# Another order for the three projections inside a turn of the second and third attention

### What does this kernel compute?

```python
def _L1_xattn_ref(q, k, v, mask, Wq, bq, Wk, bk, Wv, bv, Wo, bo):
    # H = 16 heads of 8
    qh = _split_heads(q @ Wq.T + bq)
    kh = _split_heads(k @ Wk.T + bk)
    vh = _split_heads(v @ Wv.T + bv)
    scores = jnp.einsum('bhqd,bhkd->bhqk', qh, kh) * scale
    scores = jnp.where(mask == 0, jnp.float32(-1000000000.0), scores)
    probs = jax.nn.softmax(scores, axis=-1)
    attn = jnp.einsum('bhqk,bhkd->bhqd', probs, vh)
    concat = attn.transpose(0, 2, 1, 3).reshape(q.shape[0], q.shape[1], E)
    return concat @ Wo.T + bo
...
x = x + jnp.tanh(g_xattn[1]) * _L1_xattn_ref(_layernorm(x, axis=-1), ctx_1024, ctx_1024, mask_1x1xSxS2_if1, ...)
x = x + jnp.tanh(g_ffn[1]) * _L1_ffn_ref(_layernorm(x, axis=-1), ...)
x = x + jnp.tanh(g_xattn[2]) * _L2_xattn_ref(_layernorm(x, axis=-1), ctx_1024, ctx_1024, mask_BxS2_if1, ...)
x = x + jnp.tanh(g_ffn[2]) * _L2_ffn_ref(_layernorm(x, axis=-1), L2_ffn_weight, L2_ffn_bias)
```

### What does the change do?

In the second and third attention the queries' projection of chunk u+1 (TensorE) and its copy (ScalarE) move from the second quarter to the end of the first, and the values' projection and copy move from the end of the first quarter to the end of the third. The keys stay in the second. The counts of the two semaphores that all three share (q_ps, q_ev) are renumbered by a new function, and whoever waits for a use asks it, the wait of the context's load (through v_ready) included. The order of the sync engine's own issues stays as it was.

```diff
--- before.py
+++ after.py
@@ -43,6 +43,7 @@
 QUSES = [5, 3, 3, 3]
 WATT = [(0, 1, 2, 3), (0, 1, 2, 3), (0, 4, 5, 1), (0, 2, 3, 4)]
 ATT = [0, 1, 3, 4]
+SHIFTED = (1, 2)
 FFP = {1: 2}
 LNB = [0, CHUNKS, 2 * CHUNKS, 3 * CHUNKS + 1, 4 * CHUNKS + 1]
 
@@ -272,10 +273,19 @@
             if lay == 0:
                 e.wait_ge(v_ok, val(i, u, 1, 1))
             else:
-                e.wait_ge(q_ev, val(i, u, QUSES[lay], qbase(lay) + 2))
+                e.wait_ge(q_ev, q_count(lay, "v", i, u))
 
         def qbase(lay):
             return CHUNKS * sum(QUSES[:lay])
+
+        def q_count(lay, use, i, u):
+
+            if lay not in SHIFTED:
+                return val(i, u, QUSES[lay], qbase(lay) + {"k": 1, "v": 2, "q": QUSES[lay]}[use])
+            edge = {("k", 0): 1, ("v", 0): 2, ("q", 0): 3, ("k", 1): 4, ("v", CHUNKS - 1): 3 * CHUNKS}
+            if i is None and (use, u) in edge:
+                return qbase(lay) + edge[(use, u)]
+            return val(i, u, 3, qbase(lay) + {"k": 0, "q": 2, "v": 4}[use])
 
         def ahead(u, s, by):
 
@@ -347,7 +357,7 @@
                 if lay == 0:
                     sp.wait_ge(kt_ok, val(i, u, 1, 1))
                 else:
-                    sp.wait_ge(q_ev, val(i, u, QUSES[lay], qbase(lay) + 1))
+                    sp.wait_ge(q_ev, q_count(lay, "k", i, u))
                 if lay == 0 and i is None and u < 2:
                     sp.wait_ge(kexp_z, u + 1)
                 if lay > 0 and i is None and u == 0:
@@ -827,7 +837,7 @@
 
             def q_use(lay, i, u, j, dst, done=None, **kw):
 
-                e.wait_ge(q_ps, val(i, u, QUSES[lay], qbase(lay) + j + 1))
+                e.wait_ge(q_ps, val(i, u, 5, j + 1) if lay == 0 else q_count(lay, "k" if j == 0 else "q", i, u))
                 ins = e.activation(dst, (psY if lay == 0 and j in (1, 3) else psQ)[:, :], ACT.Identity, **kw)
                 ins.then_inc(q_ev, 1)
                 return ins
@@ -860,7 +870,7 @@
                     e.wait_ge(kt_ok, val(i, u, 1, 1))
                     q_use(lay, i, u, 3, kv_rot[:, :])
                     return
-                e.wait_ge(q_ps, val(i, u, 3, qbase(lay) + 2))
+                e.wait_ge(q_ps, q_count(lay, "v", i, u))
                 if i is not None or u >= 2:
                     e.wait_ge(pv_ps, val(i, u - 1, LT, K0 + lay * TILES))
                 elif u == 0:
@@ -977,8 +987,6 @@
 
                 def turn(i, u):
                     for s in range(LT):
-                        if s == 1:
-                            q_out(lay, i, u + 1)
                         if s == 3 and (i is not None or u + 2 < CHUNKS):
                             xt(ATT[lay], i, u + 2)
                         if s == 2 and (i is not None or u > 0):
@@ -986,9 +994,11 @@
                         p_high(lay, i, *ahead(u, s, 1))
                         exps(lay, i, *ahead(u, s, 2))
                         if s == 0:
-                            v_out(lay, i, u + 1)
+                            q_out(lay, i, u + 1)
                         if s == 1:
                             k_out(lay, i, u + 2)
+                        if s == 2:
+                            v_out(lay, i, u + 1)
                         if s % 2 == 1:
                             heads_out(lay, i, u, s // 2)
 
@@ -1030,8 +1040,6 @@
                     inside = u < CHUNKS
                     quantised = 3 <= u < CHUNKS + 3
                     for s in range(LT):
-                        if s == 1 and inside:
-                            q_out(lay, i, u + 1)
                         if s == 3 and u + 2 < CHUNKS:
                             xt(ATT[lay], i, u + 2)
                         if s == 2 and u == CHUNKS:
@@ -1042,9 +1050,11 @@
                             p_high(lay, i, *ahead(u, s, 1))
                             exps(lay, i, *ahead(u, s, 2))
                         if s == 0 and inside:
-                            v_out(lay, i, u + 1)
+                            q_out(lay, i, u + 1)
                         if s == 1 and inside:
                             k_out(lay, i, u + 2)
+                        if s == 2 and inside:
+                            v_out(lay, i, u + 1)
                         if s == 2 and quantised:
                             to16(i, u)
                         if s % 2 == 1 and inside:
@@ -1311,7 +1321,9 @@
                     return
                 e.wait_ge(ctx_in[u % 2], ctx_count(lay, i, u))
                 for j, w in enumerate((1, 4) if lay == 0 else WATT[lay][1:2]):
-                    if j == 0:
+                    if lay in SHIFTED and u > 0:
+                        e.wait_ge(q_ev, q_count(lay, "q", i, u - 1))
+                    elif j == 0:
                         q_free(lay, i, u, 0)
                     e.matmul((psY if j else psQ)[:, :], w_att[:, w, :], ctxT[:, u % 2, :], start=True, stop=True).then_inc(q_ps, 1)
 
@@ -1319,7 +1331,10 @@
                 if past(i, u):
                     return
                 for j, w in enumerate((2, 5) if lay == 0 else WATT[lay][2:3]):
-                    q_free(lay, i, u, j + 1 if lay == 0 else -1)
+                    if lay in SHIFTED and u > 0:
+                        e.wait_ge(q_ev, q_count(lay, "v", i, u - 1))
+                    else:
+                        q_free(lay, i, u, j + 1 if lay == 0 else 0 if u == 0 else -1)
                     for t in range(2 * LT):
                         for par in range(2):
                             m = e.matmul((psY if j or lay else psQ)[64 * par:64 * par + 64, t * SEQ:(t + 1) * SEQ], ctxT[:, u % 2, t * SEQ:(t + 1) * SEQ],
@@ -1330,7 +1345,10 @@
                 if past(i, u):
                     return
                 e.wait_ge(xt_sb, val(i, u, 1, LNB[ATT[lay]] + 1))
-                q_free(lay, i, u, 3 if lay == 0 else 1)
+                if lay in SHIFTED:
+                    e.wait_ge(q_ev, q_count(lay, "k", i, u))
+                else:
+                    q_free(lay, i, u, 3 if lay == 0 else 1)
                 e.matmul(psQ[:, :], w_att[:, 0, :], xT[:, u % 2, :], start=True, stop=True).then_inc(q_ps, 1)
 
             def scores(lay, i, u, s):
@@ -1339,7 +1357,7 @@
                 b = u % 2
                 if s == 0:
                     e.wait_ge(kexp_in, val(i, u, 16 * H, 16 * H * (lay * CHUNKS + 1)))
-                    e.wait_ge(q_ev, val(i, u, QUSES[lay], qbase(lay) + QUSES[lay]))
+                    e.wait_ge(q_ev, q_count(lay, "q", i, u))
 
                 e.wait_ge(s_sub, val(i, u, LT, K0 + lay * TILES + s))
                 masked = lay in (1, 2)
@@ -1452,16 +1470,16 @@
                 def turn(i, u):
                     for s in range(LT):
                         scores(lay, i, *ahead(u, s, 2))
-                        if s == 1:
-                            q_proj(lay, i, u + 1)
                         if s == 3 and (i is not None or u + 2 < CHUNKS):
                             ln_t(ATT[lay], i, u + 2)
                         p_turn(lay, i, *ahead(u, s, 1))
                         weigh(lay, i, u, s)
                         if s == 0:
-                            v_proj(lay, i, u + 1)
+                            q_proj(lay, i, u + 1)
                         if s == 1:
                             k_proj(lay, i, u + 2)
+                        if s == 2:
+                            v_proj(lay, i, u + 1)
                         if s == 3 and (i is not None or u > 0):
                             out_proj(lay, i, u - 1)
 
@@ -1490,7 +1508,7 @@
                         e.wait_ge(q_ev, qbase(lay + 1) + 3)
                     e.wait_ge(FQ["q16"], val(i, u, 1, -2))
                     if i is not None or u + 2 < CHUNKS:
-                        e.wait_ge(q_ev, val(i, u + 2, QUSES[lay], qbase(lay) + 1))
+                        e.wait_ge(q_ev, q_count(lay, "k", i, u + 2))
                     else:
                         e.wait_ge(q_ev, qbase(lay + 1))
                     for t in range(LT):
@@ -1513,10 +1531,6 @@
                     for s in range(LT):
                         if inside:
                             scores(lay, i, *ahead(u, s, 2))
-                        if s == 1 and inside and u >= 4:
-                            e.wait_ge(FQ["y16"], val(i, u, 1, -3))
-                        if s == 1 and inside:
-                            q_proj(lay, i, u + 1)
                         if s == 1 and quantised:
                             turn_x(i, u)
                         if s == 2 and u == CHUNKS:
@@ -1528,10 +1542,14 @@
                         if inside:
                             p_turn(lay, i, *ahead(u, s, 1))
                             weigh(lay, i, u, s)
+                        if s == 0 and inside and u >= 4:
+                            e.wait_ge(FQ["y16"], val(i, u, 1, -3))
                         if s == 0 and inside:
-                            v_proj(lay, i, u + 1)
+                            q_proj(lay, i, u + 1)
                         if s == 1 and inside:
```

(2 more changed lines are left out.)

### What did one profiled run look like?

How to read it: one execution, slowest core, us unless ns; L and a number is a source line. 1 busy time by engine, 2 the same in 40 slices (tenths; PEclk the granted TensorE clock), 3 DMA queues, 4 the chain that set the end, 5 groups by cost and what they waited for, 6 DMA issues and landing times. The chain is left out here.

```text
span 2706.5 us, 65883 instructions
## 1 busy us (share of the span) xinstructions
PE 2268.0 (84%) x23798; PEld 1652.3 (61%) x23798; DVE 1557.2 (58%) x4193; ACT 1409.6 (52%) x2147; POOL 963.0 (36%) x1041
## 2 busy tenths in 40 slices
PE   5888774899996999789999998999778887189993
PEld 3555553699984555567777774555545554078982
DVE  5788886544444887622222225899768998323333
ACT  4666652333333777644545445777656675044441
POOL 4447775444443221100000000122111466734555
PEclk8998995999998999989999998999889999589996
DMA  3322222266662444356000001333222333167777
GB/s 107 100 83 81 82 84 85 92 210 205 208 194 76 125 123 114 121 228 298 17 0 0 0 0 44 105 98 100 85 59 76 101 109 101 51 196 217 222 223 235
DMA packets 180687, 315.05 MB, mean 116 GB/s; under 512 B 27985, under 2 KB 102745, under 8 KB 179482
## 3 DMA queue, kind: packets, MB, share of 16 engines
q1 hardware_dynamic: 116658, 152.24, 19.6%
q10 hardware_dynamic: 46528, 123.96, 14.0%
q0 software_dynamic: 17280, 35.95, 3.9%
HBM read 221.60 MB, written 112.59 MB: 123 GB/s over the span
## 5 line engine op out<-in xcount | busy, mean ns | idle before, releaser
L1876 DVE TENSOR_REDUCE mx<-psS 128x16 f32<-128x1024 f32 x256 | 312.5, 1221 | 180.9 <-PE psS L1361 177.1
L781 POOL DMA_INDIRECT yg<-ysb,yidx x284 | 275.7, 971 | 339.0 <-DVE ysb L2336 153.3
L1372 PEld LDWEIGHTS psT<-ident,work 128*128 128x128 f32 x2048 | 237.8, 147 | 170.4 <-ACT work L901 95.0
L1361 PE MATMUL psS<-kexp,qT 64*64 64x512 f32 x2048 | 283.9, 624 | 57.4 <-DVE work L1878 41.9
L909 ACT ACTIVATE work<-psT 128x1024 f32<-128x1024 f32 x256 | 261.0, 1020 | 112.5 <-PE psT L1372 111.9
L1372 PE MATMUL psT<-ident,work 128*128 128x128 f32 x2048 | 287.2, 285 | 37.6 <-ACT work L901 17.6
L1878 DVE TENSOR_TENSOR work<-psS,mx 128x1024 f32<-128x1024 f32 x256 | 313.4, 1224 | 8.8
L901 ACT ACTIVATE work<-work 128x1024 f32<-128x1024 f32 x256 | 269.6, 1053 | 87.2 <-DVE work L1878 82.1
L568 POOL TENSOR_TENSOR ve<-mv,eps 128x4 f32<-128x4 f32 x81 | 16.4, 202 | 818.8 <-DVE mv L1810 818.2
L1730 PEld LDWEIGHTS psY<-w_ffn,work 128*128 128x128 f32 x1988 | 244.3, 192 | 13.7 <-DVE work L2313 4.4
L1730 PE MATMUL psY<-w_ffn,work 128*128 128x128 f32 x1988 | 245.6, 275 | 4.8 <-DVE ysb L2336 3.2
(11 more groups left out here) (259 smaller groups left out, 4264.5 us busy)
## 6 DMA issues: line engine op xcount, KB each, us to landing
w_ffn<-in_wmoe ACTq DMA_DIRECT2D x71, 578.0 KB, 4.1
w_ffn<-in_wmoe ACTq DMA_DIRECT2D x71, 576.0 KB, 3.8
xg<-in_pads SPq DMA_DIRECT2D x8, 4356.0 KB
rawd<-raw ACTq DMA_DIRECT2D x64, 512.0 KB
vsum<-rawd SPq DMA_DIRECT2D x128, 256.0 KB
xin<-xg SPq DMA_DIRECT2D x142, 132.0 KB
ctxT<-in_ctxT SPq DMA_DIRECT2D x64, 256.0 KB, 5.1
kexp<-kT SPq DMA_DIRECT2D x1016, 16.0 KB
```

Of the source, the lines that this page charges most:

```text
L781: e.indirect_dma_start(out=yg, out_offset=bass.IndirectOffsetOnAxis(ap=yidx[:, b, t:t + 1], axis=0), in_=ysb[:, b, t, :], in_offset=None, ...
L1361: m = e.matmul(psS[64 * half:64 * half + 64, 512 * k:512 * k + 512], qT[64 * k:64 * k + 64, b, c:c + SEQ], kexp[64 * k:64 * k + 64, b, :, ...
L1372: m = e.transpose(psT[:, r * P:(r + 1) * P], sc[:, s % 2, 2 * r:2 * r + 2, :].rearrange("p a b -> p (a b)"), ident[:, :])
L1876: e.tensor_reduce(mx[:, :], src, AX, ALU.max).then_inc(s_max, 1)
```

### How long did it take before?

| | |
|---|---|
| time, median of 3 (lowest to highest) | 2701.94 us (2701.33 to 2712.09) |
| the profiled execution's own time | 2708.47 us |
| its span | 2706.5 us, mean granted TensorE clock 0.93 |
| PE / PEld busy | 2268.0 us (84%) / 1652.3 us (61%) |
| DVE busy | 1557.2 us (58%) |
| ACT busy | 1409.6 us (52%) |
| POOL busy | 963.0 us (36%) |
| second attention, 1000 to 1100 us from the start: PE, DVE, ACT busy | 91.93, 80.41, 73.33 us |
| third attention, 1700 to 1900 us: PE, DVE, ACT busy | 182.69, 183.56, 154.28 us |

### What happened to the run time?

| | before | after |
|---|---|---|
| time, median of 8 | 2706.96 us (2701.33 to 2713.91) | 2835.59 us (2827.49 to 2844.57) |
| span of the profiled execution | 2706.5 us | 2827.2 us |
| mean granted TensorE clock | 0.93 | 0.91 |
| VectorE idle ahead of the maximum | 180.9 us | 296.8 us |

The account below looks back on a forecast made before the run. The prediction took the sync engine's issues to decide: a loop of 22.6 us plus about 1 us, 23.6 instead of 17.9 us a turn, so 26 x 5.7 = 148 us added, giving 2850 us (range 2800 to 2890).

Parts of the forecast that it names:

- The loop's terms: Parts of one turn, from context issue through key issues, heads and inverse to values' copy: 22.6 us, with gaps 23.6 us.
- the time from the issue of the heads' load to the inverse: Part of the turn from the sync engine's heads' load to the inverse, put at 6.9 us.
- All other terms: Rest of the turn: context issue 0.5, key issues 10.8, inverse to end of exponentials 3.15, values' copy 1.2 us.
- The two attentions taken as alike: Third attention taken to be like the second: 13 turns in each, 5.7 us more a turn, 148 us together.
- The link that was named too narrowly: Key transfers delay the next heads' load on the sync engine, which ScalarE needs before the next values' copy; 23.6 us a turn.
- The gain of the emptier second quarter: One projection fewer in the second quarter cuts VectorE's 0.98 us wait at the third's start, saving 0.5 to 0.8 us a turn.
- the case in which the loop doesn't bind: Sync engine has slack for the late context load; 0.55 us saved over 32 turns, 2684 us; chance of faster 0.05.

### Why was the prediction right, and where its terms were off?

**The outcome and its cause.** The prediction was 2850 us, slower; measured were 2835.59 us, slower by 4.75% (4.55% to 4.96%). The main cause is that the moved values' copy releases the context load late, and that other issues stand behind this load on the sync engine. The engine issues, one behind the other, the context load, the 16 key transfers (11 us) and the heads' load. The context load waits for the values' copy, because it writes over the context that the values' projection reads. Once that copy was moved to the third quarter, behind ScalarE's inverse and exponentials, the 11 us of key issues came behind it and the next inverse came behind them: a loop of 22.3 us a turn in the second attention and 22.9 us in the third, where turns had 17.6 and 18.0 us in the mean. Two runs show it from both sides. With all projections in their new places and only the context load moved behind the tenth key transfer, the kernel took 2700.4 us, 0.9969 of the kernel before. With all projections in their old places and only the context load's wait made late, it took 2826.4 us, 1.0451.

**That wait is the engine's, not the transfer's.** The traces show it: the keys had been copied by ScalarE long before they were issued (a copy at 1001.88 to 1002.57, the issue at 1012.05). The Trainium skill (Perfetto Trace Analysis, section "DMA Instruction — HWDGE (DVE, Sync)") says the same in general: the semaphore wait is in the issuing sequencer, ahead of the making of descriptors. By that rule everything behind a waiting load waits too; the trace agrees, with the keys' first issue 1.1 us behind the context load in a turn of the second attention and 1.6 us behind it in one of the third.

**The loop's terms.** The prediction summed 22.6 us and about 1 us for gaps, 23.6 us, and so 148 us in all. Measured were 22.1 us in one turn of the second attention, 22.3 in the mean, and 129 us in all. The step that was too large is the time from the issue of the heads' load to the inverse: 6.9 us was read from the kernel before, 5.4 us were measured after. In the kernel before, the loads of the context and of the expert rows followed it within 2.5 us, and the DMA engines were busy 0.65 of these 6.9 us; afterwards the sync engine issued nothing for 9.8 us behind it, and they were busy 0.29 of the 5.4 us. That the loads shared the DMA engines would explain it, but no run tested that. The context load is not enough to explain it: with that load moved behind the tenth key transfer, and only the expert rows following the heads, the term was still 6.5 us, at a share of 0.60. The cause of this term's size stays open. All other terms held within 0.2 us: key issues 11.0 for 10.8, inverse to the end of the exponentials 3.15 for 3.15, values' copy 1.1 for 1.2.

**The two attentions taken as alike.** The prediction gave both attentions the same 5.7 us more a turn. Measured were 4.7 us in the second and 4.95 us in the third, in the mean of 12 turns. The loop of the third is 0.6 us a turn longer, of which 0.5 us is the issue of the mask loads ahead of the keys (0.85 us, where the expert rows take 0.39). So taking them as alike cost little.

**The link that was named too narrowly.** The prediction held that the loop runs through the heads' load. With that load issued by ScalarE, beside the key issues and no longer behind them, the kernel still took 2823.0 us, 1.0414. There is a second branch from the key issues to the values' copy that is nearly as long: in that run TensorE gets the keys 2.3 us after the last issue, has stood for 3.8 us by then and makes scores and transposes at the lower clock (1.95 and 1.97 us instead of 1.03 and 1.04 to 1.09), and the values' projection stands behind them. In the changed kernel itself this branch ended about 1 us ahead of the heads' one. What both branches share, the wait of the context load and the 11 us of key issues, is the cause; the heads' load is only the longer of two ways back.

**The gain of the emptier second quarter.** The prediction held that with one projection fewer in the second quarter VectorE would wait less at the start of the third, for 0.5 to 0.8 us a turn, and it counted 0.55 us over 32 turns for the case in which the loop doesn't bind. With the context load behind the tenth key transfer, the new places gave 2700.4 us and the old ones 2704.4 us; the difference of the means is 5.6 us (95% interval 1.5 to 9.8), where 0.55 us over 32 turns would be 17.6 us. In the second attention that wait fell from 1.0 to 0.25 us and the turn by 0.46 us, close to what was predicted. In the third the turn fell by less than 0.1 us. There VectorE's own list is longer (masks, and the statistics and scaling of the quantised layer), it was busy for 216.8 of 240 us in that run, and it began the third quarter's maximum without idle time in the kernel before already. The step that failed is that the gain was counted over both attentions: the row from which it was taken, 0.98 us of idle time, was of the second alone.

### What carries over to other kernels?

Before moving a step that frees a buffer, look at who waits for it, and at what stands behind that waiter in the same issuing engine: here a load that takes 0.34 us to issue held up 11 us of other issues. If a late release is wanted, move the load behind what doesn't depend on it; that one edit turned 1.0475 into 0.9969. When such a loop is found, follow every branch through the shared stretch before freeing one, since the next may be as long.

### What did the runs show of the hardware?

Issue time on the sync engine was the scarce thing in this loop, and not the DMA engines' time: 16 transfers of 16 KB took 10.8 to 11.0 us to issue, 0.68 us each, while the DMA engines were busy 0.44 of the time before and 0.29 after (1000 to 1100 us). The Trainium skill (DMA: Bandwidth & Descriptors, section "Issuing engines are not separate DMA queues") says that issuing from several engines at once saves only the sequencer's time, "which is usually small relative to the DMA itself". In this kernel it isn't small: one issue took 0.68 us, TensorE had the last of the 16 transfers 1.6 us after its issue ended, and the 16 issues together were about 60% of a turn of 17.9 us. The measured rows decide.

In a turn of the changed kernel TensorE paused for 4.16 us. The granted clock fell to 0.50 (1.2 GHz) before the pause was over, stayed there for about the first 4 us of the work behind it, and was 1.00 (2.4 GHz) again from 1030 us on; the mean from 1000 to 1100 us was 0.86, and 0.98 in the kernel before. The Trainium skill (TensorE: Matmul & The Clock Gate, section "What's actually happening") says that the clock follows how busy the engine has been, and knows the same two levels; the trace agrees. So a wait on a transfer also lengthened the matmuls behind it: one tile's scores and its transposes took 0.9 us more each.
